# Loading the weights of a group of heads in pieces of 256 KB instead of two loads of 2 MB

## The edit

The load of `wq` is cut into eight pieces (`i` is the quarter of the contraction, `c` the half of the heads), the load of `wo` into eight (one for each head). In the last unit of a group (`b == NB - 1`) SyncE issues the four `wq` pieces of heads 0 to 3 in the turns of heads 4 and 5, two pieces for heads 4 to 7 in head 7, and the `wo` pieces of heads 0 to 3 in heads 4 to 7; in the first unit of the new group it issues the last two `wq` pieces in head 0 and the `wo` pieces of heads 4 to 7 in heads 0 to 3. The semaphores are split by half, and TensorE waits on a half ahead of head 0 and head 4.

```diff
@@ -1233,16 +1233,15 @@
         wo = sb("wo_s", [128, GRP, 2, 512], fp16)
         kb = sb("keys", [128, 2, 2, NKP], fp16)
         vb = sb("values", [128, 2, KT1, 2 * HD], fp16)
-        wq_loaded, wo_loaded = sem("wq_loaded"), sem("wo_loaded")
+        wq_loaded, wo_loaded = [sem(f"wq_loaded{j}") for j in range(2)], [sem(f"wo_loaded{j}") for j in range(2)]
         k_loaded, v_loaded = [sem(f"k_loaded{e}") for e in range(2)], [sem(f"v_loaded{e}") for e in range(2)]
 
-        def load_wq(sp, kv):
-            sp.dma_start(wq[:, :, :, :, :].rearrange("p i c s n -> p (i c) (s n)"),
-                         wq_scr[bass.ds(kv, 1)].rearrange("a i p n -> p (a i) n")).then_inc(wq_loaded, 16)
-
-        def load_wo(sp, kv):
-            sp.dma_start(wo[:, :, :, :].rearrange("p i s n -> p i (s n)"),
-                         wo_scr[bass.ds(kv, 1)].rearrange("a i p n -> p (a i) n")).then_inc(wo_loaded, 16)
+        def load_wq(sp, kv, c, i):
+
+            sp.dma_start(wq[:, i, c].rearrange("p s n -> p (s n)"), wq_scr[kv, 2 * i + c]).then_inc(wq_loaded[c], 16)
+
+        def load_wo(sp, kv, h):
+            sp.dma_start(wo[:, h].rearrange("p s n -> p (s n)"), wo_scr[kv, h]).then_inc(wo_loaded[h // 4], 16)
 
         def load_keys(sp, kv, b):
             sp.dma_start(kb[:, b % 2, :, NTOK:NKP],
@@ -1254,10 +1253,14 @@
                 "h p (t n) -> p (h t) n", t=KT0)).then_inc(v_loaded[b % 2], 16)
 
         def first_loads(sp):
-            load_wq(sp, 0)
+            for i in range(DC):
+                load_wq(sp, 0, 0, i)
             load_keys(sp, 0, 0)
+            for i in range(DC):
+                load_wq(sp, 0, 1, i)
             load_values(sp, 0, 0)
-            load_wo(sp, 0)
+            for h in range(GRP):
+                load_wo(sp, 0, h)
 
         layer_norm_turned(nc, ps, K, xT, SX, "c", (), first_loads)
 
@@ -1307,14 +1310,32 @@
                 sp.dma_start_transpose(pT[:, h % 2, KT1:2 * KT1, q * 128:(q + 1) * 128], hl[:, q, 1, :]
                                        ).then_inc(t_done[q], 16)
 
+            def weights(u, kv, b, h, q):
+
+
+                if b == NB - 1 and kv + 1 < KVH:
+                    if h in (4, 5):
+                        if (h, q) == (4, 0):
+                            sp.wait_ge(q_ready, u * GRP + GRP // 2)
+                        load_wq(sp, kv + 1, 0, (h - 4) * 2 + q)
+                    if h == 7:
+                        if q == 0:
+                            sp.wait_ge(q_ready, (u + 1) * GRP)
+                        load_wq(sp, kv + 1, 1, q)
+                    if h in (4, 5, 6, 7) and q == 1:
+                        load_wo(sp, kv + 1, h - 4)
+                if b == 0 and kv:
+                    if h == 0:
+                        load_wq(sp, kv, 1, 2 + q)
+                    if h in (0, 1, 2, 3) and q == 1:
+                        load_wo(sp, kv, h + 4)
+
             def unit(kv, b, following):
                 u = kv * NB + b
                 for h in range(GRP):
                     for q in range(QT):
                         turn(u, h, q)
-                        if (h, q) == (1, 1) and b == 0 and kv:
-                            sp.wait_ge(wo_ready, u * QT)
-                            load_wo(sp, kv)
+                        weights(u, kv, b, h, q)
                         if following is None:
                             continue
                         if (h, q) == (0, 0):
@@ -1323,9 +1344,6 @@
                         if (h, q) == (2, 0):
                             sp.wait_ge(pv_done, u * GRP + 2)
                             load_values(sp, *following)
-                        if (h, q) == (5, 0) and b == NB - 1:
-                            sp.wait_ge(q_ready, (u + 1) * GRP)
-                            load_wq(sp, kv + 1)
 
             for u in range(NU):
                 kv, b = u // NB, u % NB
@@ -1532,8 +1550,8 @@
             def query(u, h):
 
                 tok = tokens(u)
-                if h == 0:
-                    pe.wait_ge(wq_loaded, (u // NB + 1) * 16)
+                if h % 4 == 0:
+                    pe.wait_ge(wq_loaded[h // 4], (u // NB + 1) * 16 * DC)
                 for i in range(DC):
                     last = mm3(nc, small, [wq[:, i, h // 4, s, h % 4 * HD:(h % 4 + 1) * HD] for s in range(2)],
                                [tok[s][:, i, :] for s in range(2)], i == 0, i == DC - 1)
@@ -1568,8 +1586,8 @@
 
 
                 pe.wait_ge(ot_lo, u * GRP + h + 2)
-                if h == 0:
-                    pe.wait_ge(wo_loaded, (u // NB + 1) * 16)
+                if h % 4 == 0:
+                    pe.wait_ge(wo_loaded[h // 4], (u // NB + 1) * 64)
                 for q in range(QT):
                     if h == 0:
```

## What the kernel has to compute

```python
hidden_states = jnp.concatenate([context, latents], axis=1)      # 1601 + 256 rows
q = (latents @ Wq).reshape(b, q_len, N_KV_HEADS, N_GROUPS, HEAD_DIM)
k = (hidden_states @ Wk).reshape(b, kv_len, N_KV_HEADS, HEAD_DIM)
v = (hidden_states @ Wv).reshape(b, kv_len, N_KV_HEADS, HEAD_DIM)
scores = jnp.einsum('bqhgd,bkhd->bhgqk', q, k) * scale
attn = jax.nn.softmax(scores.astype(jnp.float32), axis=-1).astype(q.dtype)
out = jnp.einsum('bhgqk,bkhd->bqhgd', attn, v)
return out.reshape(b, q_len, N_HEADS * HEAD_DIM) @ Wo
```

## Baseline

| | us |
|---|---|
| median of 3 runs | 2375.52 (2362.98 to 2379.11) |
| the profiled execution | 2377.33 |
| its span in the trace | 2375.5 |
| TensorE matmuls (PE), busy | 2214.9, 93% |
| VectorE (DVE), busy | 1738.9, 73% |
| ScalarE (ACT), busy | 1308.1, 55% |

### Profiler output for the unedited kernel

The page is one execution under the profiler, slowest core; times in us unless marked ns, Lnnn a source line. Parts: engine busy times, 40 slices in busy tenths (PEclk is TensorE's granted clock), DMA queues, the critical chain, the costliest instruction groups (busy, mean ns, idle before and its releaser), DMA issues. The chain is left out here.

```text
span 2375.5 us, 40650 instructions
## 1 busy us (share of the span) xinstructions
PE 2214.9 (93%) x14826; PEld 1426.3 (60%) x14830; DVE 1738.9 (73%) x2663; ACT 1308.1 (55%) x1963; POOL 475.4 (20%) x851
## 2 busy tenths in 40 slices
PE   6998989797689999999999999899999999999978
PEld 3544444343357666666776666667666667667655
DVE  5554545356678887877888788788878878888866
ACT  3232323124366676766666666566766656666741
POOL 2888887500010000000000000000000100000000
PEclk8999999898899999999999999999999999999999
DMA  8787788743489999999999999999999999999971
GB/s 257 239 204 255 200 265 186 182 117 75 139 160 153 195 167 163 181 196 200 165 188 167 165 190 184 211 166 178 180 150 194 189 210 169 172 186 162 162 138 38
DMA packets 1164037, 421.62 MB, mean 177 GB/s; under 512 B 1115714, under 2 KB 1115714, under 8 KB 1163842
## 3 DMA queue, kind: packets, MB, share of 16 engines
q1 hardware_dynamic: 1150450, 381.21, 82.9%
q0 software_dynamic: 10240, 33.56, 4.5%
q10 hardware_dynamic: 3152, 4.20, 0.5%
HBM read 98.52 MB, written 45.63 MB: 61 GB/s over the span
## 5 line engine op out<-in xcount | busy, mean ns | idle before, releaser
L1367 ACT ACTIVATE weights<-ps,row_max 128x1024 f32<-128x1024 f32 (+1 forms) x512 | 525.3, 1031 | 397.3 <-DVE row_max L1438 397.3
L1436 DVE TENSOR_REDUCE row_max<-ps 128x1 f32<-128x1024 f32 (+1 forms) x512 | 552.0, 1120 | 205.4 <-PE ps L62 197.2
L1417 DVE SCALAR_TENSOR_TENSOR weights<-weights,row_sum 128x1857 f16<-128x1857 f32 x256 | 550.7, 2151 | 27.8 <-ACT weights L1373 27.5
L1373 ACT ACTIVATE weights<-weights,row_sum 128x1857 f16<-128x1857 f32 x256 | 473.1, 1848 | 138.2 <-DMA weightsT<-weights 97.3
L60 PE MATMUL ps<-weightsT,values 128*128 128x256 f16 x1792 | 488.4, 273 | 1.7 <-issue 1.7
L62 PE MATMUL ps<-weightsT,values 128*128 128x256 f16 x1792 | 488.4, 273 | 0.0
L61 PE MATMUL ps<-weightsT,values 128*128 128x256 f16 x1792 | 488.4, 273 | 0.0
L60 PE MATMUL ps<-keys,qT 128*128 128x512 f16 (+1 forms) x1024 | 372.8, 364 | 34.5 <-ACT weights L1367 25.7
L61 PE MATMUL ps<-keys,qT 128*128 128x512 f16 (+1 forms) x1024 | 372.1, 363 | 0.0
L62 PE MATMUL ps<-keys,qT 128*128 128x512 f16 (+1 forms) x1024 | 371.4, 363 | 0.0
L1342 POOL COPY weights<-weights 128x63 f16<-128x63 f16 x256 | 60.8, 237 | 1528.2 <-ACT weights L1373 1528.2
(11 more groups left out here) (269 smaller groups left out, 3584.2 us busy)
## 6 DMA issues: line engine op xcount, KB each, us to landing
values<-v_scr SPq DMA_DIRECT2D x16, 832.0 KB, 5.8
k_scr<-k_stage SPq DMA_DIRECT2D x16, 801.0 KB, 7.4
keys<-k_scr SPq DMA_DIRECT2D x16, 801.0 KB, 5.9
ctx_raw<-in_ctx_dram SPq DMA_DIRECT2D x12, 1024.0 KB, 13.6
v_scr<-v_stage SPq DMA_DIRECT2D x12, 1024.0 KB, 5.2
wp_raw<-in_L_xattn_Wq_dram POOLq DMA_DIRECT2D x32, 256.0 KB, 4.6
fp_raw<-in_L_ffn_w_up_dram SPq DMA_DIRECT2D x16, 512.0 KB, 5.5
wq_scr<-wp_spl POOLq DMA_DIRECT2D x32, 256.0 KB, 4.9
```

The lines of the kernel that those rows point to most:

```text
L1367: nc.scalar.activation(sc[:, q, o:o + w], scores_half(f), ACT.Exp, bias=mx[:, q, 2:3], scale=1.0 / (SQ * SX), accum_out=rs[:, q, f:f + 1]) ...
L1373: nc.scalar.activation(hl[:, q, 0, 0:NK], sc[:, q, :], ACT.Copy, scale=rs[:, q, 3:4]).then_inc(h_done, 1)
L1417: nc.vector.scalar_tensor_tensor(dst, src, scale, hi, ALU.mult, ALU.subtract).then_inc(done, 1)
L1436: last = nc.vector.reduce_max(mx[:, q, f:f + 1], scores_half(f), AX.X)
```

## Measured

The edit hardly moved the run time (-0.33%).

The changed kernel takes 2363.9 us (median of 12 runs, 2361.91 to 2374.34) against 2374.85 us for the kernel before. The ratio is 0.9967 with a 95% interval of 0.9951 to 0.9982, that is 4 to 12 us, 8 us in the middle, of 2375 us. Forecast were 2355 us, in a range of 2346 to 2370 us: the direction was right, and the saving was less than half of the 20.5 us forecast.

A forecast was written before the change was run, and what follows sets the result against it. TensorE was taken as the limit in the second attention, with no slack elsewhere. From 2375.5 us, about 22 us (15.3 idle, 4.8 slower running, 1.8 wq gaps) came off and 1.5 us for pieces went on: 2355 us, range 2346 to 2370.

The forecast's parts named there:

- TensorE's three idle stretches of 5.1 us: Second attention, each ending some 15 us or more after a 2 MB wo load's issue: 5.08 + 5.12 + 5.10 = 15.3 us removed.
- the low clock behind them: After each of the three gaps, mean granted clock 0.72, 0.86, 0.72 over 12 us: slower running of 4.8 us removed.
- the wq loads cost another 1.8 us: Second attention: the 2 MB wq loads leave gaps of 1.3 us and 0.5 us, 1.8 us to be removed.
- the pieces cost 1.5 us: 48 pieces of 256 KB replace six loads; 0.5 us allowed a group, fullest head being the first of a new group.
- the late transposes stop ScalarE and through it TensorE: Transposes queued behind the wo load come late, ScalarE can't refill its buffer, scores stop: three gaps of about 5.1 us.
- The rival that was named: Each of 48 pieces delays a transpose by 1.3 us, adding 62 us, about 2416 us; slower by over 1% had chance 0.05.

## Review

### Why the prediction was wrong

It said that TensorE's three idle stretches of 5.1 us belong to the 2 MB loads of wo, that the low clock behind them does too, that the wq loads cost another 1.8 us, that the pieces cost 1.5 us, and that 22 us less 1.5 us come off the end.

- **That the late transposes stop ScalarE and through it TensorE** was right. Before, ScalarE stood 8.0 us for a transpose issued behind the first wo load; with pieces the waits of TensorE for the exponentials fell from 17.5 to 5.2 us.
- **That all of the idle time in those stretches comes off** is the step that failed, and it is the main cause of the small gain. At the end of its loop body, every two units, TensorE's jump back takes 4.1 to 5.8 us, of which its queued matmuls cover some 2.3 us. The wo loads sat just ahead of every second jump, so that two waits ran at the same time, and the list of waits named only the later of the two. At the three places TensorE idled 15.3 us before; in the changed kernel it still idles 10.3 us there, now waiting for its own instructions, and 15.6 us in a kernel with no weight load after the first group at all. That kernel took 2363.5 us, 10 us (5 to 15) less than before: this is the price of all the loads, with SyncE's waits ahead of them, where 22 us had been put down. The changed kernel, with 8 us (4 to 12), comes as low within the intervals. Taking the jump away agrees from the other side: with TensorE's loop written out and the loads as before, the kernel took 2363.9 us, 8 to 10 us less than before, with 0.9 us left of the waits for its own instructions. What stays open is the size: with the loop moved by one unit, so that no jump falls near a wo load, the pieces gained 16 us (about 8 to 24), and with TensorE's loop written out 7 us (about 0 to 15), where behind its own jump VectorE still held up the chain.
- **That the low clock belongs to the loads** held in part. Over 12 us at the three gaps the granted clock was 0.72, 0.86 and 0.72; over 12 us that hold the slow stretch at the same places it was 0.86 three times with the loads gone, and 1.00, 0.86 and 0.86 in the changed kernel. In the kernel before it was 0.86 at two of the three jumps without a load. So of a loss of 0.70, summed over the three windows, 0.42 stays without any load, and 0.28 in the changed kernel. The term was also read too low: TensorE worked 13.2 us in the stretches behind the three gaps that ran at half speed (its 1.2 GHz level), which cost 6.6 us and not 4.8 us.
- **That the wq loads' 1.8 us come off** held: the changed kernel has no gap in the heads where they were.
- **That the pieces cost 0.5 us a group** was too little. A new group's first head issues 768 KB of pieces next to 801 KB of keys, and the changed kernel had new gaps of 2.3, 2.7 and 1.2 us from one matmul's start to the next one head ahead of the jump. Leaving those three pieces out removed the gaps, and that kernel took 2357.4 us, a ratio of 0.9953 against 0.9967: about 1 to 2 us a group, though the two intervals overlap. The comparison with the whole 2 MB wq load, which cost at most 1.3 us, misled; that load had no keys beside it, and heads with as many pieces and no keys show at most 0.2 us of waits for ScalarE.
- The rival that was named, 48 pieces that each delay TensorE by 1.3 us, did not occur: the waits for ScalarE over all pieces were 5.2 us.

The saving in the two traces adds up otherwise than forecast: TensorE's idle time went down by 4.5 us (28.2 to 23.7 us), where 15.3 and 1.8 less 1.5, that is 15.6 us, had been put down. The profile before held the warning: the same list of waits had 10.7 us of TensorE waiting for issue, and the windows 410 us apart were held against 12 us of full work, not against the ends of the iterations between them.

### What to carry to other kernels

Before a gap is put down to a load, look at the same place of the loop in an iteration that has no such load; what is idle there too stays when the load goes. A list of waits names the one that ends last, and a shorter wait underneath it comes to light when that one goes, so the gain is at most the difference of the two and not the longer. A load that shares its queue with transposes on which other engines depend is better spread, and each piece wants a slot that does not already hold a large load.

### What the runs showed of the hardware

The jump back of a loop with a large body was the surprise. TensorE's branch took 3.7 to 5.9 us each time that it jumped, in all six kernels that keep its loop and with or without weight loads, and 0.08 us where it left the loop. VectorE's branch itself is recorded with 0.06 to 0.08 us, and its next instruction came 4.0 us late. The profile's instruction queue fits that: in the kernel before, a packet of 16 KB starts on it 1.7 to 2.7 us after the start of each of TensorE's six jumps, and with TensorE written out there are 17 packets less. In the changed kernel three of the second waits behind the jumps, which end at 1104.6, 1515.6 and 1925.8 us, each end 2.4 us after the start of another such packet. The row of the kernel without weight loads, and the row of the kernel before with TensorE written out (queue, packets, MB, share):

```profile
q8 instruction: 129, 2.11, 0.3%
```

```profile
q8 instruction: 112, 1.84, 0.3%
```

The Trainium skill, in "Runtime: NRT & Kernel Launch", section "Instruction fetch mechanics", says that a taken branch whose target lies outside the pages at hand forces a DMA fetch of the target before the engine can go on; the trace agrees, with 3.7 to 5.9 us for each and, in the kernel before, a packet within each. The Trainium skill, in "Advanced Engine Details and Errata", section "Control Flow Timing", puts a compare-and-branch at about 108 ns; TensorE's branch is near that where it leaves the loop (80 ns), and where it jumps back the measured 3.7 to 5.9 us decide.
